# Cross attention in plain fp32 on two halves of 64 array columns, two chunks of features per step

## The edit

All high and low parts go from the cross attention. Keys, queries and probabilities are plain fp32 (the decoder keeps its split). A stage has 8 steps of two chunks each, without a ring in PSUM: ScalarE copies the first chunk's transposes out, VectorE the second's. The queries (64 columns) are the stationary operand of two matmuls, one on array columns 0 to 63 for keys 0 to 383 of a half, one on columns 64 to 127 for keys 384 to 767; they write the two halves of PSUM's partitions. The value products do the same with the probabilities of these two groups of keys, straight from the loaded rows. The 65 keys left over in the first half go to either side in turn. A transpose of 128 x 128 probabilities now serves both sides. GpSimd has no work in this part. The softmax reads scores from PSUM on 128 partitions and joins the maxima and sums of the sides. The decoder's first two weight tiles are loaded and split while the cross attention still runs, and the router's weights are loaded earlier.

```diff
+SIDES, JOINT = 2, 3
+MAIN = JOINT * P
+ODD = TILES[0][6]
+ODD_AT = SIDES * MAIN
 STAGES = HALVES * B
-STEPS = STAGES * DC
-RING = 2
-LAG = 2
-NAT = 4
-
-
-def pair_units():
-
+CHUNKS = 2
+PER = DC // CHUNKS
+STEPS = STAGES * PER
+PV_AT = 2
+E_LAST = STEPS + PV_AT
+ALL_STEPS = E_LAST + 8
+
+
...
+Q_AT = (PER + 5, PER + 6)
+
+
+def side_transposes():
+
+    at = {}
+    for h in range(STAGES):
+        t = PER * (h + 1) + PV_AT
+        if h == STAGES - 1 or h % HALVES == 0:
+            at[t, 0] = [("e", h, 0), ("e", h, 1)]
+            at[t, 1] = [("e", h, 2)] + ([("odd", h, 0)] if h % HALVES == 0 else [])
+        else:
+            at[t, 0], at[t, 1] = [("e", h, 0)], [("e", h, 1)]
+            at[t + 1, 0] = [("e", h, 2)]
+    for b in range(1, B):
+        for n, i in enumerate(Q_AT):
+            for u in range(CHUNKS):
+                at[HALVES * PER * (b - 1) + i, u] = [("q", b, 8 * n + 4 * u + k) for k in range(4)]
+    return at
+
+
...
-    def cross_scalar(act):
+            if t in WEIGHT_LOAD_AT:
+                aside(sp, WEIGHT_LOAD_AT.index(t))
+
+    def cross_scalar(act, aside):
         act.wait_ge(first_q_done, 1)
-        act.activation(q_t[:, :, 0:LQ], ps_s[:].rearrange("p (c q) -> p c q", q=LQ), ACT.Copy).then_inc(first_q_hi, 1)
-
...
+                act.wait_ge(t_done[0], evacuations(t))
                 if t < STEPS:
-                    w = KEYS[t // DC % HALVES]
-                    i = act.activation(ct_hi[:, t % RING, 0:w], ps_t[:, t % RING, 0:w], ACT.Copy)
-                for dst, src in side_home(t):
-                    i = act.activation(dst[:, :, 0:LQ], src, ACT.Copy)
-                i.then_inc(hi_done, 1)
-            if t % DC == 2 and 0 <= h < STAGES:
+                    ins = act.activation(ct[:, t % 2, 0, 0:width(t)], ps_t[:, 0, 0:width(t)], ACT.Copy)
+                for dst, src in side_copies(t, 0):
+                    ins = act.activation(dst, src, ACT.Copy)
+                ins.then_inc(first_copied, 1)
+            if i == 0 and 0 <= h < STAGES:
+                x = h % HALVES
+                if x == 0:
+                    both(act, s_done, h + 1)
+                    act.activation(odd_half[:], ps_s[LQ:P, h % 2, MAIN:MAIN + ODD], ACT.Copy).then_inc(odd_copied, 1)
+                act.wait_ge(max_done, h + 1)
+                act.activation(mx_low[:, x:x + 1], mx[LQ:P, x:x + 1], ACT.Copy).then_inc(max_low, 1)
+                act.wait_ge(neg_ready, h + 1)
+                act.activation(neg_max[LQ:P, x:x + 1], neg_max[0:LQ, x:x + 1], ACT.Copy).then_inc(stats_ready, 1)
+            if i == 1 and 0 <= h < STAGES:
                 exponentials(h)
-            for u, uh, n in PAIR_AT.get(t, []):
-                natural_high(u, uh, n)
...
+        def maxima(h):
             x = h % HALVES
-            dve.wait_ge(scores_read, h + 1)
-            dst = run_max if x == 0 else mx
-            link(dve.tensor_reduce(dst[:, x:x + 1], scores[:, 0:KEYS[x]], AX.X, ALU.max))
-            if x:
-                link(dve.tensor_scalar(run_max[:, 1:2], mx[:, 1:2], run_max[:, 0:1], None, ALU.max))
-            dve.tensor_scalar(neg_max[:, x:x + 1], run_max[:, x:x + 1], -1.0, None, ALU.mult).then_inc(stats_ready, 1)
+            both(dve, s_done, h + 1)
+            if x == 0:
+                dve.wait_ge(odd_copied, h // HALVES + 1)
+            dve.tensor_reduce(mx[:, x:x + 1], ps_s[:, h % 2, 0:MAIN], AX.X, ALU.max).then_inc(max_done, 1)
+            if x == 0:
+                link(dve.tensor_tensor(odd_s[:], ps_s[0:LQ, h % 2, MAIN:MAIN + ODD], odd_half[:], ALU.add))
+                link(dve.tensor_reduce(mx_odd[:], odd_s[:], AX.X, ALU.max))
+            dve.wait_ge(max_done, h + 1)
+            dve.wait_ge(max_low, h + 1)
+            other = mx_odd[:] if x == 0 else run_max[:, 0:1]
+            link(dve.tensor_scalar(run_max[:, x:x + 1], mx[0:LQ, x:x + 1], mx_low[:, x:x + 1], other, ALU.max, ALU.max))
+            dve.tensor_scalar(neg_max[0:LQ, x:x + 1], run_max[:, x:x + 1], -1.0, None, ALU.mult).then_inc(neg_ready, 1)
 
...
+                dve.wait_ge(t_done[1], evacuations(t))
                 if t < STEPS:
-                    w = KEYS[t // DC % HALVES]
-                    i = dve.tensor_tensor(ct_lo[:, t % RING, 0:w], ps_t[:, t % RING, 0:w],
-                                          ct_hi[:, t % RING, 0:w].bitcast(F32), ALU.subtract)
-                for dst, src in side_home(t):
-                    i = dve.tensor_tensor(dst[:, :, LQ:2 * LQ], src, dst[:, :, 0:LQ].bitcast(F32), ALU.subtract)
-                i.then_inc(lo_done, 1)
-            if g == 1 and 0 <= h < STAGES:
-                block_stats(h)
-            for u, uh, n in PAIR_AT.get(t, []):
-                if ON_DVE[u]:
-                    natural_low(u, uh, n)
-            if g == TOTAL_AT and h > 0 and h % HALVES == 1:
+                    ins = dve.tensor_copy(ct[:, t % 2, 1, 0:width(t)], ps_t[:, 1, 0:width(t)])
+                for dst, src in side_copies(t, 1):
+                    ins = dve.tensor_copy(dst, src)
+                ins.then_inc(second_copied, 1)
+            if i == 0 and 0 <= h < STAGES:
+                maxima(h)
...
         def score_step(t):
-            stage, g = divmod(t, DC)
+            stage, i = divmod(t, PER)
             b, x = divmod(stage, HALVES)
-            pe.wait_ge(lo_done, t + 1)
-            if b and x == 0 and any(g == lo for _, _, lo, _ in Q_PARTS):
-                pe.wait_ge(lo_done, side_count("q", b, g))
-            if g == 0 and stage:
-
-                pe.wait_ge(scores_read, stage)
-            for ct in ct_hi, ct_lo:
-                for lo, hi in ((0, 512), (512, WIDE[x])):
-                    i = pe.matmul(ps_s[:, lo:hi], q_t[:, g, :], ct[:, t % RING, lo:hi],
-                                  start=g == 0 and ct is ct_hi, stop=g == DC - 1 and ct is ct_lo)
-            i.then_inc(s_done, 1)
-
-        def product(h, i):
-            x = h % HALVES
-            c, n, tiles = USES[x][i]
-            u = before_half(h, PAIRS_OF) + n
-            pe.wait_ge(nat_dve if ON_DVE[u] else nat_pool, LOW_N[u])
-            first = i == 0 or USES[x][i - 1][0] != c
-            if first and not (h == 0 and c < 2):
-
-                ph, pc = (h, c - 2) if c >= 2 else (h - 1, c + 2)
-                s = first_out if ph % HALVES == 0 else finished
-                pe.wait_ge(s, NCOL * (ph // HALVES) + pc + 1)
+            bank = stage % 2
+            if i == 0 and stage >= 2:
+                pe.wait_ge(e_ready, 3 * ((stage - 2) // HALVES) + (1 if x == 0 else 3))
+            for u in range(CHUNKS):
+                g = CHUNKS * i + u
+                first, last = g == 0, g == DC - 1
+                q = q_t[:, b % 2, g, :]
+                keys = ct[:, t % 2, u, :]
+                ins = [pe.matmul(ps_s[side(a), bank, 0:MAIN], q, keys[:, a * MAIN:(a + 1) * MAIN], start=first, stop=last)
+                       for a in range(SIDES)]
+                if x == 0:
+                    ins[u] = pe.matmul(ps_s[side(u), bank, MAIN:MAIN + ODD], q, keys[:, ODD_AT:ODD_AT + ODD], start=False,
+                                       stop=g >= DC - 2, skip_group_check=True)
+            return ins
+
+        def scores(t):
+            ins = score_step(t)
+            if t % PER == PER - 1:
+                for a in range(SIDES):
+                    ins[a].then_inc(s_done[a], 1)
+
+        def product(h, n):
+            b, x = divmod(h, HALVES)
+            what, c, j = USES[x][n]
+            first = x == 0 and c % 2 == 1
             if c == 0:
-                pe.wait_ge(lo_done, side_count("e", h, tiles[-1][0]))
-            p = TILES[x][tiles[0][0]]
-            for k, half in tiles:
-                for nat in nat_hi, nat_lo:
-                    ins = pe.matmul(group_bank(c), e_t[0:p, x, k, :], nat[0:p, u % NAT, half, :],
-                                    start=first and (k, half) == tiles[0] and nat is nat_hi,
-                                    stop=i == GROUP_END[x][c] and (k, half) == tiles[-1] and nat is nat_lo)
-            ins.then_inc(pv_done, 1)
+                u, te = copy_of("odd" if what == "odd" else "e", h, j)
+                pe.wait_ge((first_copied, second_copied)[u], evacuations(te))
+            if what == "joint" and j == 0 and (c == 0 or x == 1 or c % 2 == 0) or what == "odd":
+                free_bank(h, c + 1 if what == "odd" else c)
+            for a in range(SIDES):
+                if what == "odd":
+                    pe_lhs, col, tile = e_odd[0:ODD, :], c + a, raw[x][0:ODD, c + a, 6, :]
+                    start, stop = a == 1, a == 0
+                else:
+                    pe_lhs, col, tile = e_t[:, x, j, side(a)], c, raw[x][:, c, a * JOINT + j, :]
+                    start = j == 0 and not (first and a == 1)
+                    stop = j == JOINT - 1 and not (x == 0 and c % 2 == 0 and a == 0)
+                pe.matmul(group_bank(h, col)[side(a), :], pe_lhs, tile, start=start, stop=stop).then_inc(pv_done[a], 1)
+
...
```

(200 more changed lines are left out.)

369 lines of the change are left out of this document (159 added, 210 removed).

## What the kernel has to compute

```python
x = x + _L0_xattn_ref(_layernorm(x), ctx_4096)
# a = einsum('bqd,bkd->bqk', query, key); e = softmax(a)
# c = einsum('bqk,bkd->bqd', e, key)
x = x + _L0_attn_ref(_layernorm(x), w_q, w_k, w_v, w_o)
x = x + _L0_ffn_ref(_layernorm(x), A_w, B_w, Wq_w, keys)
```

## Baseline

| | us |
|---|---|
| time, median of 3 runs (1800.03 to 1800.66) | 1800.04 |
| the profiled execution's own time | 1800.28 |
| its span | 1798.5 |
| TensorE busy | 1705.6 (95%) |
| GpSimd busy | 841.4 (47%) |
| ScalarE busy | 770.4 (43%) |
| VectorE busy | 722.5 (40%) |

### One profiled run, no edit

How to read it: one execution, slowest core, us unless ns; L and a number is a source line. 1 busy time by engine, 2 the same in 40 slices (tenths; PEclk the granted TensorE clock), 3 DMA queues, 4 the chain that set the end, 5 groups by cost and what they waited for, 6 DMA issues and landing times.

```text
span 1798.5 us, 21785 instructions
## 1 busy us (share of the span) xinstructions
PE 1705.6 (95%) x8829; PEld 1424.5 (79%) x8829; DVE 722.5 (40%) x1178; ACT 770.4 (43%) x953; POOL 841.4 (47%) x293
## 2 busy tenths in 40 slices
PE   4899999999999996899999999999999999999999
PEld 4788878788888875788887888888888888888877
DVE  3667677685857557010120311202203012038523
ACT  2587777777777785122222121121221212222221
POOL 0387777777777782334444434344343443450010
PEclk8999999999999998899999999999999999999999
DMA  9155656656565552433322332223223242331023
GB/s 327 38 176 181 196 181 188 190 187 192 187 188 184 181 171 71 143 94 94 94 70 93 96 91 93 79 86 102 83 93 93 78 146 79 94 97 45 24 71 117
DMA packets 178887, 224.54 MB, mean 125 GB/s; under 512 B 4241, under 2 KB 102545, under 8 KB 176049
## 3 DMA queue, kind: packets, MB, share of 16 engines
q1 hardware_dynamic: 178816, 223.56, 39.5%
HBM read 212.54 MB, written 11.01 MB: 124 GB/s over the span
## 4 chain that ended last, share of the span: by engine, by line
PE 84%; ACT 6%; DVE 5%; SPq 2%; DMA 2%; issue 1%; DVEq 0%
PE ps L777 18%; PE ps L779 18%; PE ps L778 17%; PE ps L703 9%; PE ps L723 8%; PE ps L666 8%; PE ps L1489 2%; ACT xa_nat_hi L450 2%; SPq L378 2%; ACT xa_ct_hi L475 1%; PE ps L1603 1%; PE ps L1510 1%; DVE xa_scores L540 1%; DMA xa_xq<-in_x 1%; DVE xa_ct_lo L608 1%
## 5 line engine op out<-in xcount | busy, mean ns | idle before, releaser
L1076 POOL TENSOR_TENSOR w_lo<-raw,w_hi 128x2048 fp32r<-128x2048 f32 x77 | 354.3, 4601 | 580.3 <-ACT w_hi L1124 580.3
L437 POOL TENSOR_TENSOR xa_nat_lo<-xa_raw_a,xa_nat_hi 128x1024 fp32r<-128x1024 f32 (+1 forms) x112 | 267.4, 2406 | 138.7 <-ACT xa_nat_hi L450 138.7
L608 DVE TENSOR_TENSOR xa_ct_lo<-ps,xa_ct_hi 128x833 fp32r<-128x833 f32 (+1 forms) x256 | 253.0, 989 | 177.1 <-ACT xa_ct_hi L475 91.2
L777 PE MATMUL ps<-h_hi,w_hi 128*128 128x512 f32 x800 | 317.9, 397 | 0.0
L778 PE MATMUL ps<-h_lo,w_hi 128*128 128x512 f32 x800 | 312.9, 391 | 0.0
L779 PE MATMUL ps<-h_hi,w_lo 128*128 128x512 f32 x800 | 312.7, 391 | 0.0
L475 ACT ACTIVATE xa_ct_hi<-ps 128x833 fp32r<-128x833 f32 (+1 forms) x256 | 214.6, 839 | 155.9 <-PE ps L666 102.1
L1311 DVE TENSOR_TENSOR rows<-rows,ps 128x512 f32<-128x512 f32 x128 | 88.0, 687 | 427.4 <-PE ps L779 427.4
L1124 ACT ACTIVATE w_hi<-raw 128x2048 fp32r<-128x2048 f32 x77 | 147.4, 1914 | 244.9 <-PE ps L779 240.4
L437 POOL TENSOR_TENSOR xa_nat_lo<-xa_raw_b,xa_nat_hi 128x1024 fp32r<-128x1024 f32 x84 | 200.7, 2396 | 62.5 <-ACT xa_nat_hi L450 60.2
L777 PE MATMUL ps<-w_hi,o_hi 128*128 128x512 f32 x528 | 208.0, 394 | 6.1 <-ACT sa_q_t L1162 4.1
(11 more groups left out here) (198 smaller groups left out, 2268.6 us busy)
## 6 DMA issues: line engine op xcount, KB each, us to landing
xa_raw_a<-in_ctx SPq DMA_DIRECT2D x32, 1536.0 KB
xa_raw_b<-in_ctx SPq DMA_DIRECT2D x32, 1536.0 KB, 7.2
raw<-in_L_attn_w_q SPq DMA_DIRECT2D x32, 1024.0 KB, 5.7
raw<-in_L_attn_w_o SPq DMA_DIRECT2D x30, 1024.0 KB, 5.0
raw<-in_L_attn_w_k SPq DMA_DIRECT2D x8, 1024.0 KB, 5.3
raw<-in_L_attn_w_v SPq DMA_DIRECT2D x8, 1024.0 KB, 5.3
xa_xq<-in_x SPq DMA_DIRECT2D x8, 512.0 KB, 5.3
xa_raw_a<-in_ctx SPq DMA_DIRECT2D x32, 128.0 KB
```

Source lines behind the costliest of these rows:

```text
L437: pool.tensor_tensor(nat_lo[0:p, u % NAT, :, :], src, nat_hi[0:p, u % NAT, :, :].bitcast(F32), ALU.subtract).then_inc(nat_pool, 1)
L608: i = dve.tensor_tensor(ct_lo[:, t % RING, 0:w], ps_t[:, t % RING, 0:w], ct_hi[:, t % RING, 0:w].bitcast(F32), ALU.subtract)
L777: pe.matmul(out, hi, mov_hi, start=first, stop=False)
L1076: pool.tensor_tensor(w_lo[:, n, :], raw[:, n, :], w_hi[:, n, :].bitcast(F32), ALU.subtract).then_inc(w_lo_done, 1)
```

## Expected

TensorE was taken to bound the cross attention, with low parts and weight loads on the path at the handover. 1800 - 40 (cross attention) - 25 (handover) = 1735 us, range 1685 to 1785.

## Timing with the edit

New time over old: 0.9622, so faster.

The changed kernel takes 1732.09 us, median of 4 runs (1731.34 to 1732.93), against 1800.03 before: a ratio of 0.9622, 95% interval 0.9606 to 0.9639. That is 67.9 us less.

What follows compares the result with a forecast made beforehand.

Steps and rivals of the forecast that it cites:

- The price of a matmul: Cross attention on TensorE: one plain fp32 matmul of 256 columns on half the array costs 0.21 to 0.25 us, halves overlapping.
- the case without overlap: Cross attention: column halves do not overlap, scores and values cost twice as much, about 2080 us; slower side 0.17 in all.
- The cross attention's 40 us: Cross attention: net gain of 5 us a batch, 40 us in all, with matmul time hardly changed.
- half of the turns between kinds of work: Cross attention on TensorE: half of the switches between kinds of work go, about 0.1 us each.
- stalls of a step on its copies: Cross attention: a step's stalls on copies are gained; no separate size given, within the net 5 us a batch.
- Half of the transposes of probabilities: Cross attention on TensorE: half of these transposes are saved; no separate size given, within the net 5 us a batch.
- The crowded step of VectorE: Cross attention: VectorE gets one crowded step per batch, which gives 1 to 2 us of the gain back.
- The handover's 25 us: Handover to the decoder: low parts, w_k load and router weights load leave the path, last products start earlier; about 25 us.
- The load of the router weights: Handover to the decoder: this load, 8.72 us, holds the path and goes.
- earlier last products: Handover to the decoder: the last products start earlier, as part of the about 25 us; no separate size given.

## Afterwards

### Why the prediction was right

The forecast was 1735 us from 1800: 40 us less in the cross attention and 25 us less at the handover to the decoder. Measured were 1732.09 us (ratio 0.9622, interval 0.9606 to 0.9639), 47.2 us less up to the last batch's softmax and 20.3 us less behind it. What lets the change gain at all is that plain fp32 matmuls on the two column halves run at the same time. Two of them, on 512 columns each, take 0.91 us together with a turn where four fp32r matmuls took 1.02, so TensorE's pace hardly changed (4.62 us for two chunks against 4.72); without the overlap the kernel takes 2065.85 us. On that footing the gain comes mainly from time in which TensorE stood still or ran at its lower clock. In the cross attention its waits fell from 3.9 to 1.0 us a batch, and five falls of its clock went that cost 1.5 us each; together that is 3.9 of the 6.1 us by which a batch got shorter. At the handover the last values' low parts and the loads of the decoder's first weights left its path. Two parts are isolated by runs. With one score bank in place of two, 12.4 us come back in the profiled execution and 16.3 in the median; with the decoder's first weights loaded late, 13.2 us. That is 26 to 30 of the 67.9 us; the rest is read from the traces and no run isolates it.

- *The price of a matmul.* It was read from eight instructions of a half-array fp32 product in the decoder that took 1.14 us, taken as overlapping halves. Forecast: 0.85 to 0.95 us for a pair of products without the turn and 0.65 to 0.75 for the scores of a chunk. Measured: 0.86 (on each half the instructions start 0.43 us apart; 0.91 with the turn) and 0.67. With both sides on the same 64 columns the kernel took 2065.85 us; the forecast had 2080 for the case without overlap. This step held, and it is the one that decides the sign. The Trainium skill, "TensorEngine Tiling (Array Packing)", section Tiling Modes, has different tiles execute weight loads and matmuls in parallel; by that rule the trace agrees, with two score matmuls starting within 0.1 us of each other. The Trainium skill, "FP8 and Floating Point Precision", section TensorE Precision Notes, counts four passes for true fp32; the trace agrees: a plain fp32 matmul is two instructions, each of 0.33 us for 384 columns, and the fp32r products of the kernel before start 0.23 us apart for 512 columns (at 302.73 and 302.96), which is 0.17 us for 384. So each of the two instructions takes twice, and the matmul four times, what one fp32r matmul takes.
- *The cross attention's 40 us.* Forecast 5 us a batch, measured 6.08. The sum was near, but partly by luck, as its terms were others. It counted on half of the turns between kinds of work, about 0.1 us each. This did not come: twelve transposes with their turns take 1.46 us against 1.16 before, 2.3 us a batch more, since TensorE now changes between 128 and 64 array columns around them. It counted on stalls of a step on its copies. What TensorE had waited for, 24.1 us between 100 and 600 us, was where one stage (half of a batch's keys) follows another: 16.1 us for the one score area being read by VectorE, and only 8.0 for a copy, that of the probabilities. The waits that went are 2.8 us a batch; with one score bank put back in the changed kernel 12.4 to 16.3 us of the whole come back. And it put the clock at nothing, though the kernel before ran this part at 0.98: behind the same wait of 1.97 us the same 26 matmul instructions took 5.35 us with the clock at its lower level for 3.4 us of them, and 3.85 without. Five such falls in seven batches are 1.1 us a batch, and the changed kernel has none between 53 and 640 us. The scores are 1.9 us a batch shorter, from the steps: 0.09 us a chunk (0.67 against 0.76) in the half of 768 keys, and 0.03 (0.73 against 0.76) in the half of 833, where the 65 odd keys need matmuls of their own. Half of the transposes of probabilities were forecast to go; they did, for 0.5 us a batch.
- *The crowded step of VectorE.* Forecast: VectorE has one step per batch with more work than fits, and 1 to 2 us a batch are given back. The trace has VectorE normalizing queries (0.98 us from 289.55) ahead of its copy (290.46), and TensorE's transposes start at 291.51 after 1.19 us of idle time; such a wait occurs 6 times in 500 us, about once a batch, for 1.1 us in the middle. Held, at its lower end.
- *The handover's 25 us.* Forecast: the low parts (3.65 us), the load of the first key weights (5.26) and of the router weights (8.72) leave the path, and the last products start earlier. Measured 22.2 up to the first matmuls of the grouped attention; 2.0 of them are lost again later in the decoder, which leaves 20.3. The three are gone from the chain, as forecast. Two sizes were off. The load of the router weights was put in with its whole 8.72 us, but TensorE had waited only 5.2 us for it, and 5.0 came. And what was left of the 25 us, 7.4 for earlier last products, had no row. In the chain now stands the folding of the last four columns, 2.8 to 3.6 us each on VectorE and ScalarE in turn, and TensorE still waited 8.4 us for the normalized rows, against 9.3 before. About 3.5 us of the 22.2 are the clock, which before was at its lower level from 727.6 to 737.9 us. With the early weight load and split alone undone the kernel took 1745.25 us, 13.2 more.

### What to carry to other kernels

If the stationary operand has only 64 columns, plain fp32 on the two column halves cost TensorE here what high and low parts in fp32r cost on the full width (4.62 us against 4.72 for two chunks), and all the splitting on the other engines is saved. Issue the two halves in turn, one matmul each. With all matmuls of one half issued before those of the other, a step with four score instructions of a half in a row lost nothing, and one with six lost 0.64 us. Put work on all 128 columns and work on 64 into few large groups, as each change between them costs time. Much of the time saved came not from the arithmetic but from what the freed memory and engines allowed: a second score bank (12 to 16 us) and weights loaded ahead (13 us). And read the granted clock of the whole stage before the forecast, not of one stretch: a stretch of 100 us at 1.00 hid a lower clock once in almost every batch.

### What the runs showed of the hardware

- The halves do not start their matmuls in the program's order. When each step issued all matmuls of side 0 (columns 0 to 63) before those of side 1 (columns 64 to 127), the kernel took 1773.7 us instead of 1732.1. In it a matmul of side 1 started 0.01 us after the third of side 0's six score instructions, and a value product before the last score of the other half. The Trainium skill, "TensorE: Matmul & The Clock Gate", section Part 3: Packing small matmuls, says that matmuls start strictly in program order and only weight loads are pulled ahead; here the measurement decides against it, for matmuls on different column halves. The look ahead has an end. Behind four instructions of side 0 the first of side 1 started within 0.1 us of side 0's first, and behind six only with the third: three were skipped both times. The lag cost 0.64 us in each of the 64 steps with six, and none in the others.
- A change between work on 128 and on 64 array columns cost about 0.15 us more than one at full width, by an estimate from the steps: twelve transposes with a change on either side take 1.46 us from start to start, and twice six between matmuls on all columns 1.16.
- The clock can fall at short waits, too. In the kernel before it was at 1.2 GHz for 3.4 us at five of six waits of 1.97 us, within 1.5 us of their ends, and not at the sixth, at 347 us. In the changed kernel, whose waits in this part are at most 1.2 us, it did not fall between 53 and 640 us. But with one score bank it did not fall between 52 and 652 us either, though a wait of 3.3 us stands in that run. So the length of the wait alone does not decide it, and what does stays open.
- A low mean clock beside a long wait costs little. At the handover the clock was at its lower level from 640.1 to 650.3 us after the change, and with the weights late from 638.6 to 662.5 us, in both from within TensorE's wait for the normalized rows until some us behind it:

```profile
640.10:650.30 10.20, 5.73 (x24) 5.44 (x25) 8.54 (x22) 4.22 (x6) 0.00 (x0) 0.50 0.31 89
```

```profile
638.60:662.50 23.90, 4.17 (x20) 4.17 (x21) 11.31 (x22) 8.77 (x10) 9.03 (x2) 0.50 0.37 102
```

The columns are the stretch, its length, the busy time of PE, PEld, DVE, ACT and POOL, the granted clock, and the DMA share and GB/s; the first row is the changed kernel, the second the one with late weights. TensorE had work for 5.73 us of the first stretch and for 4.17 of the second. The first matmuls on the normalized rows start 13.8 us later with late weights (658.33 against 644.57), and the span is 13.0 us longer (1744.0 against 1731.0): the clock added nothing to the delay.
